# Reordering the two ends of the second layer in a one-core, two-layer transformer kernel

## What was changed

At the opening of the second layer, the middle part of the split is cut into a remainder and a cast, and DVE makes batch 0's remainder before it normalises batch 1. DVE, not ACT, copies batch 1's turned input out of PSUM. The split of batch 1 now comes ahead of batch 0's maxima, and the normalising of batch 2 behind the first four of them. POOL requests the gather of batch 3 after both low parts. SyncE and ACT issue batch 1's remaining stack loads ahead of batch 0's first rows of maxima.

At the end, DVE scales groups 0 and 1 of the first half, POOL group 2, and ACT group 3 (before: DVE 0, POOL 1, ACT 2 and 3). The second half's roots are taken in three pieces (4, 4 and 8 blocks) instead of four, ACT scales 3, 3, 3 and 2 blocks of its four groups (before 3 each), POOL the rest, and the last group is stored in two halves, the second from ACT.

```diff
-        ACT_BLOCKS = 3
+        ACT_BLOCKS = (3, 3, 3, 2)
+        def store(eng, g, pieces, piece):
+            n = GB // pieces
+            t = g * GB + (piece - 1) * n
+            eng.wait_ge(normed[g], piece)
+            eng.dma_start(out[t * P:(t + n) * P, :].rearrange("(j p) c -> p j c", p=P), result[:, t:t + n, :]).then_inc(stored, 16)
...
@@ sync: first_steps, stores @@
                 load_high_queries(1)
+                load_other_queries(1)
                 rows_to_stack(0, 0)
-                load_other_queries(1)
                 rows_to_stack(0, 1)
...
-            for g in range(HALVES * GROUPS):
-                sp.wait_ge(normed[g], 1)
-                sp.dma_start(out[g * W:(g + 1) * W, :].rearrange("(j p) c -> p j c", p=P),
-                             result[:, g * GB:(g + 1) * GB, :]).then_inc(stored, 16)
-            sp.wait_ge(stored, 16 * HALVES * GROUPS)
+            for g in range(HALVES * GROUPS - 1):
+                store(sp, g, 1, 1)
+            store(sp, HALVES * GROUPS - 1, 2, 1)
+            sp.wait_ge(stored, 16 * (HALVES * GROUPS + 1))
@@ scalar: first_steps, end @@
                 load_keys(0, 0)
-                x_out(1)
                 load_keys(0, 1)
...
                 values_out(0, 1)
-                maxima_out(0, 0)
                 load_keys(1, 1)
                 load_keys(1, 2)
+                maxima_out(0, 0)
                 values_out(0, 2)
...
-            scale_last(0, 2, range(0, 2))
+            scale_last(0, 3, range(0, 2))
             gelu3(RUNS - 1)
-            scale_last(0, 2, range(2, 4))
+            scale_last(0, 3, range(2, 4))
             tanh4(RUNS - 1)
-            scale_last(0, 3, range(GB))
             for g in range(GROUPS):
-                act.wait_ge(factor_step, 4 + 2 * (g + 1))
-                scale_last(1, g, range(ACT_BLOCKS))
+                act.wait_ge(factor_step, 4 + 2 * min(g + 1, 3))
+                scale_last(1, g, range(ACT_BLOCKS[g]))
+            store(act, HALVES * GROUPS - 1, 2, 2)
@@ vector: first_steps (lower_parts is remainder, then middle_part) @@
                 add_expert(1)
+                remainder(0)
                 second_input(1)
-                lower_parts(0)
+                middle_part(0)
+                dve.wait_ge(xT_ps, 2)
+                dve.tensor_copy(xT[1][:, :], ps_m[:, 0:N]).then_inc(xT_sb, 1)
                 add_expert(2)
-                second_input(2)
+                lower_parts(1)
                 for c in range(4):
                     maxima(0, c)
-                lower_parts(1)
+                second_input(2)
@@ vector: end @@
             last_factors(0, slice(GB, HB), 2, 2)
+            last_scale(1)
+            last_move(0, 1)
             dve.wait_ge(by_pool, 1)
-            last_move(0, 1)
+            last_move(0, 2)
             couple(5)
             variances(1)
             dve.wait_ge(by_act, 2)
-            last_move(0, 2)
-            for g in range(GROUPS):
-                last_factors(1, slice(g * GB, (g + 1) * GB), 3 + g, 4 + 2 * g)
-                if g == 0:
-                    dve.wait_ge(by_act, 3)
-                    last_move(0, 3)
-                else:
-                    dve.wait_ge(by_act, 3 + g)
-                    dve.wait_ge(by_pool, 1 + g)
-                    last_move(1, g - 1)
-            dve.wait_ge(by_act, 3 + GROUPS)
-            dve.wait_ge(by_pool, 1 + GROUPS)
-            last_move(1, GROUPS - 1)
+            last_move(0, 3)
+            last_factors(1, slice(0, GB), 3, 4)
+            last_factors(1, slice(GB, 2 * GB), 4, 6)
+            dve.wait_ge(by_act, 3)
+            dve.wait_ge(by_pool, 2)
+            last_move(1, 0)
+            last_factors(1, slice(2 * GB, HB), 5, 8)
+            for g in range(1, GROUPS):
+                dve.wait_ge(by_act, 3 + g)
+                dve.wait_ge(by_pool, 2 + g)
+                last_move(1, g, 1 if g < GROUPS - 1 else 2)
@@ gpsimd: first_steps, end @@
                 root2(1)
-                gather(3)
                 low_part(0)
                 root2(2)
                 low_part(1)
+                gather(3)
...
-            scale_last(0, 1, range(GB))
-            for g in range(GROUPS):
-                last_root(1, slice(g * GB, (g + 1) * GB))
-                if g > 0:
-                    scale_last(1, g - 1, range(ACT_BLOCKS, GB))
-            scale_last(1, GROUPS - 1, range(ACT_BLOCKS, GB))
+            scale_last(0, 2, range(GB))
+            last_root(1, slice(0, GB))
+            last_root(1, slice(GB, 2 * GB))
+            scale_last(1, 0, range(ACT_BLOCKS[0], GB))
+            last_root(1, slice(2 * GB, HB))
+            for g in range(1, GROUPS):
+                scale_last(1, g, range(ACT_BLOCKS[g], GB))
```

More of the change, by code:

```diff
@@ L2040, in divide, with remainder, middle_part @@
                                       rrep[:, :, j, :], ALU.mult).then_inc(divided, 1)
+            def remainder(b):
+                s = split.batch(b)
+                dve.wait_ge(hi_sb, b + 1)
+                at_least(dve, lo_sb, b)
+                s.did(dve.tensor_tensor(rest[:, :], ps_m[:, :], parts[b % 2][:, 0, :], ALU.subtract))
+            def middle_part(b):
+                s = split
+                s.wait()
+                s.did(dve.tensor_copy(parts[b % 2][:, 1, :], rest[:, :]))
+                s.end()
             def lower_parts(b):
                 if real(b):
[L2044 to L2050, removed]
+                    remainder(b)
+                    middle_part(b)
             def first_steps():
@@ L2203, in last_scale @@
             def last_scale(g):
-                dve.wait_ge(factor_step, 2)
+                dve.wait_ge(factor_step, 2 * g + 2)
                 for j in range(GB):
@@ L2209, in last_scale, with last_move @@
                 last.then_inc(by_self, 1)
-                dve.wait_ge(by_self, 1)
-            def last_move(s, g):
+                dve.wait_ge(by_self, g + 1)
+            def last_move(s, g, stored_apart=1):
                 for j in range(GB):
@@ L2216, in last_move @@
                                                     ALU.mult, ALU.add)
-                last.then_inc(normed[s * GROUPS + g], 1)
+                    if (j + 1) % (GB // stored_apart) == 0:
+                        last.then_inc(normed[s * GROUPS + g], 1)
             def last_step():
@@ L2378, in scale_last @@
             def scale_last(s, g, blocks):
-                pool.wait_ge(factor_step, 4 if s == 0 else 4 + 2 * (g + 1))
+                pool.wait_ge(factor_step, 4 if s == 0 else 4 + 2 * min(g + 1, 3))
                 for j in blocks:
```

## The computation

```python
x = _layernorm(x + _L0_attn_ref(x, ...))   # 16 heads of 8, RMS-normed q and k
x = _layernorm(x + _L0_ffn_ref(x, ...))    # top-1 router, 16 experts with a capacity
x = _layernorm(x + _L1_attn_ref(x, ...))   # 16 heads, causal, values of 64
x = _layernorm(x + _L1_ffn_ref(x, ...))    # 3 cycles of out = out + coupling * _twist(out)
```

```python
gf = _global_net(x.mean(axis=1, keepdims=True), ...)
out = x
for _ in range(3):
    tf = _coupling_net(out, ...)           # 128 -> 128 -> 64 -> 32 -> 1, GELU between, sigmoid
    coupling = 0.1 + adaptive_range * (0.7 * gf + 0.3 * tf - 0.5) * 2.0
    out = out + coupling * _twist(out)     # _twist permutes quarters of the channels, with signs
```

## The kernel as it stood

| what | value |
|---|---|
| time, median of 3 runs | 821.2 us (820.27 to 821.78) |
| profiled execution, its own time | 832.08 us |
| span of that profile | 830.4 us |
| busy share: PE, DVE, ACT, POOL | 93%, 63%, 56%, 37% |
| granted TensorE clock, mean | 0.981 |
| chain that ended last, largest parts | PE 41%, SPq 12%, DVE 7%, DMA 5% |
| second layer's first instructions | about 318 us |
| last DVE instruction ends | about 827.6 us |

### Profiler output for the unedited kernel

One profiled execution on the slowest core, in us unless ns is written; L12 is line 12 of the kernel. 1 busy time (PEld: TensorE's weight loads), 2 busy tenths in 40 slices (PEclk: granted clock), 3 DMA queues, 4 the chain that ended last, 5 costly groups with the idle time before them and its releaser, 6 DMA issues.

```text
span 830.4 us, 19969 instructions
## 1 busy us (share of the span) xinstructions
PE 775.0 (93%) x7472; PEld 442.4 (53%) x7472; DVE 521.8 (63%) x1400; ACT 464.3 (56%) x737; POOL 311.2 (37%) x466
## 2 busy tenths in 40 slices
PE   6899999999989997899999999999999999999992
PEld 4444444444667776455455555555556555556440
DVE  7488888886511113755766667764776666646556
ACT  3798898899322221364544445543554445554675
POOL 5134433443471004343442345432544323224505
PEclk9799999999999999999999999999999999999997
DMA  6344455433166542315542445414553234222003
GB/s 197 84 114 126 130 136 132 116 103 97 39 147 168 165 124 65 89 50 105 110 85 64 78 103 109 101 38 82 109 110 79 63 65 97 59 59 57 2 1 101
DMA packets 111740, 78.08 MB, mean 94 GB/s; under 512 B 12529, under 2 KB 103089, under 8 KB 111649
## 3 DMA queue, kind: packets, MB, share of 16 engines
q1 hardware_dynamic: 105088, 69.85, 35.1%
q0 software_dynamic: 3664, 5.70, 2.8%
q10 hardware_dynamic: 2896, 1.31, 0.6%
HBM read 37.86 MB, written 13.63 MB: 62 GB/s over the span
## 4 chain that ended last, share of the span: by engine, by line
PE 41%; SPq 12%; DVE 7%; DMA 5%; issue 4%; POOL 2%; ACT 1%; DVEq 0%; POOLq 0%
PE l_ps_v L1473 7%; PE l_ps_c L1446 6%; SPq L113 5%; SPq L115 5%; PE ex_ps_h L1067 5%; PE ex_ps_y L1086 4%; PE l_ps_d L1459 3%; DMA q_ring<-l_max_rows 3%; PE l_ps_v L1374 2%; DVE l_rden L2033 2%; PE l_by_query L1395 2%; DVE l_neg_max L2021 1%; PE l_by_key L1573 1%; PE l_by_query L1386 1%; PE l_by_key L1428 1%
## 5 line engine op out<-in xcount | busy, mean ns | idle before, releaser
L2021 DVE TENSOR_REDUCE l_neg_max<-l_by_query 128x6 bf16<-128x768 f32 x125 | 119.6, 957 | 119.1 <-PE l_by_query L1399 118.8
L2303 POOL TENSOR_SCALAR_AFFINE_SELECT l_probs<-l_probs 128x512 f32<-128x512 f32 x128 | 87.2, 681 | 195.6 <-ACT l_probs L1726 194.7
L1726 ACT ACTIVATE l_probs<-l_by_key 128x768 f32<-128x768 f32 x128 | 103.7, 810 | 69.2 <-PE l_by_key L1431 65.4
L557 ACT ACTIVATE l_probs<-l_ps_s,minus_bound 128x1024 f32<-128x1024 f32 x128 | 137.8, 1122 | 7.7 <-PE l_ps_s L399 5.8
L1446 PE MATMUL l_ps_c<-l_probs,l_values 128*64 128x256 f32 (+1 forms) x1024 | 111.9, 339 | 0.0
L1446 PEld LDWEIGHTS l_ps_c<-l_probs,l_values 128*64 128x64 f32 x1024 | 62.2, 136 | 38.8 <-issue 18.9
L414 PE MATMUL l_ps_o<-l_probs,l_vpad 128*32 128x256 f32 x1024 | 82.0, 393 | 0.2 <-ACT l_probs L557 0.2
L1747 ACT ACTIVATE l_values<-l_ps_v 128x512 f32<-128x512 f32 x63 | 37.6, 597 | 62.8 <-PE l_ps_v L1374 58.9
L1374 PE MATMUL l_ps_v<-w_v,l_xT 128*128 128x512 f32 x126 | 70.8, 644 | 0.0
L1473 PE MATMUL l_ps_v<-w_o,l_ctx 128*128 128x128 f32 x512 | 66.9, 285 | 0.0
L1473 PEld LDWEIGHTS l_ps_v<-w_o,l_ctx 128*128 128x128 f32 x512 | 60.9, 195 | 6.4 <-issue 6.2
(11 more groups left out here) (303 smaller groups left out, 1450.4 us busy)
## 6 DMA issues: line engine op xcount, KB each, us to landing
l_rrep<-rden_d SPq DMA_DIRECT2D x32, 512.0 KB
q_ring<-l_parts SPq DMA_DIRECT2D x192, 64.0 KB
k_ring<-l_parts SPq DMA_DIRECT2D x173, 64.0 KB
w_both<-in_L_ffn_w_dram SPq DMA_DIRECT2D x32, 256.0 KB, 3.3
disp_d<-zeros SPq DMA_DIRECT2D x8, 320.0 KB, 4.1
l_xin<-in_L_attn_x_dram SPq DMA_DIRECT2D x16, 128.0 KB, 2.7
l_xr<-in_L_attn_x_dram SPq DMA_DIRECT2D x16, 128.0 KB, 2.5
x_d<-l_x SPq DMA_DIRECT2D x16, 128.0 KB
```

The lines of the kernel that those rows point to most:

```text
L557: act.activation(probs[c % RING][:, :], ps_s[c % 2][:, :], ACT.Exp, bias=k["minus_bound"][:, :], scale=SCALE).then_inc(probs_sb, 1)
L1726: act.activation(probs[c % P_RING][:, :, 0:N + P], by_key[:, :, 0:N + P], ACT.Exp, scale=SCALE).then_inc(p_sb, 1)
L2021: dve.tensor_reduce(neg_max[:, :, half, :, h].rearrange("p a u -> p u a"), query_scores(b, c)[:, :, 0:3 * P].rearrange("p u (a q) -> p u a ...
L2303: pool.affine_select(out=corners, in_=corners, compare_op=ALU.is_ge, fill=0.0, base=0, pattern=[[0, 4], [1, P]], channel_multiplier=-1).th ...
```

## Expected

It took the second layer's ends to be bound by the chain of waits, the loop between by TensorE. About 1.7 us from the opening and 0.3 us from the last store made 2.0 us: 819.2 us, range 817.6 to 820.9.

## Timing with the edit

About level: a run takes 0.38% less time than it did.

| | before | after |
|---|---|---|
| median of 20 runs each, taken together | 823.68 us (820.27 to 827.13) | 820.29 us (817.19 to 825.46) |
| ratio, 95% interval | | 0.9962 (0.9947 to 0.9977), which is 3.1 us (1.9 to 4.4) |
| span of the profile | 830.35 us | 817.91 us |

The change made the kernel faster by 0.38%. The two profiles differ by 12.4 us, four times that, so their difference must be taken apart before anything is read from it. I cut both traces at the same five instructions: A, VectorE's first copy of the second layer; B, TensorE's first scores of batch 1; C, the start of the first half's last roots on GpSimd; D, the start of the second half's; and the end of the span.

The account below looks back on a forecast made before the run.

Parts of the forecast that it names:

- The low part ahead of the gather: Opening: with the later gather moved behind, GpSimd's low part begins near 331.9, bringing the first scores about 0.9 us earlier.
- the requests on SyncE: Opening: once the low part begins earlier, the DMA issues were expected to queue only a little.
- The early remainder and VectorE's copy: Opening: remainder drawn ahead of the second normalising, counted within the about 0.9 us to the first scores.
- Batch 1's split ahead of the maxima: Opening: the split moves into VectorE's idle time ahead of the scores, sparing the first maxima's transposes another 0.8 us.
- The end: End of the kernel: last factors 0.6 to 0.9 us earlier, compute end unmoved, about 0.3 us from the last store.
- the compute end: End of the kernel: stays near 827.6, since VectorE's last moves ended it already and now three crowd behind late roots.
- eight roots at once: GpSimd's last roots: taking eight blocks at once costs at most the 2.03 us of two.
- The roots: GpSimd's last roots at the end: the last factors come perhaps 0.6 to 0.9 us earlier.
- The halved store: End of the kernel: halving the last store gives about 0.3 us of the 2.8 us behind the compute end.
- A shift at the opening should pass through the loop whole.: Second layer: the long loop is bound by TensorE and untouched, so the opening's about 1.7 us carries through.
- The opening's term: Opening of the second layer: 0.9 us to the first scores and 0.8 us at the maxima, about 1.7 us.

## Afterwards

### Why the prediction was right in direction, and where its terms missed

It forecast 819.2 us, 2.0 us less than before; measured were 820.29 us against 823.68 us for before in the same comparison, 3.1 us less (1.9 to 4.4). That the time itself came out within 1.1 us of the forecast is partly luck: the forecast started from 821.2 us, the median of three runs, and 2.0 us off the later 823.68 us would have been 821.7 us. The main cause of the measured gain, as far as the traces show it, is the opening of the second layer: it is 1.45 us shorter, and the new end adds 0.45 us. The times agree with this but do not rank the two: with the opening's changes alone the kernel was 2.2 us faster (0.1 to 4.4), with the end's alone 1.8 us (0.2 to 3.5), more than the 0.45 us that its trace shows.

**The low part ahead of the gather, forecast 0.9 us.** Right cause, size too large. GpSimd made batch 0's low part only behind a request for a later gather. With that gather alone moved, the low part started 0.88 us sooner behind the high part, and the first scores came 6.45 us behind the start of the high part on ScalarE instead of 7.08 us: 0.63 us. In all six traces with the gather moved it was 6.37 to 6.45 us, in the five with the gather in its old place 7.06 to 7.68 us. The term was mis-sized because the requests on SyncE bind next, for which the forecast had allowed some 0.1 us. In the changed kernel the low part ended at 324.78 us, its load was requested at 325.57 us, and six requests in a row took 4.18 us.

**The early remainder and VectorE's copy.** They were taken as part of those 0.9 us. The remainder's early place started the low part 0.4 us sooner, and those 0.4 us went into waiting for SyncE: with the change the scores came 6.42 us behind the high part, with the gather alone moved 6.45 us. To the first scores of batch 1 it was 17.95 us with the early remainder and the copy, and 17.99 us without them, both times with batch 1's split in its old place. So the two gave nothing that can be seen.

**Batch 1's split ahead of the maxima, forecast 0.8 us.** Confirmed from both sides, as one move of the split and of batch 1's loads; their shares were not separated. From the first scores to the fifth maximum it is 6.07 us with the old order and 5.37 us with the new; put into the kernel before, the new order gave 5.37 us, and taken out of the changed kernel, the old gave 6.07 us: 0.70 us. Another 0.1 us comes behind it, where the first scores of batch 1 no longer wait 0.21 us for their loads; taken out of the changed kernel, the move costs 0.49 us there.

**Both together.** The gather's move alone left the opening only about 0.2 us shorter, because batch 1's loads then bound (a wait of 0.43 us); the split's move alone gave 0.8 us; together they gave 1.45 us. The prediction added the terms to 1.7 us and did not see that one needs the other.

**The end.** Here one step failed: the compute end was forecast to stay. It came 0.31 us earlier, 8.10 us behind the last roots' start instead of 8.41 us, since GpSimd's one-block scaling between the roots took 0.46 us instead of 0.72 us and eight roots at once 1.63 us, where the forecast allowed 2.03 us. The roots were done 1.25 us earlier instead of the 0.6 to 0.9 us forecast, so the twelve last moves started sooner than reckoned. The halved store was forecast at 0.3 us and gave 0.15 us: with the store whole again the stretch behind the last instruction was 2.75 us, with it halved 2.59 us. The opening's term was 0.25 us too large and the end's 0.15 us too small, so the forecast's 2.0 us lies close to the 1.9 us seen in the traces partly because two misses offset each other.

**"A shift at the opening should pass through the loop whole."** The traces can neither confirm nor refute this to a microsecond, because the untouched loop scatters by more. From the first scores of batch 1 to the first half's last roots it took 458.6 to 461.9 us in the six traces with batch 1's split ahead of the maxima (mean 460.3) and 459.6 to 464.1 us in the five without (mean 462.4). The means suggest a further gain of some 2 us, but the ranges overlap, and the old opening with an added delay had 459.6 us. The changed kernel with its opening delayed by 1.5 us was still 2.2 us faster than before (-0.2 to 4.5). So 1.9 us of the gain are shown where they arise. That lies at the lower edge of the measured interval. Whether the rest, about 1.2 us, is scatter or a loop that the new opening really eases stays open.

**What the scatter is made of.** At one point of the loop a late store, and the loads behind it, stopped TensorE in ten of the eleven traces, and in nine of them its clock fell behind that. The changed kernel, and the kernel with the opening's changes alone, in the same stretch of the loop (columns: us, busy us of PE, PEld, DVE, ACT, POOL with counts, PEclk, DMA share, GB/s):

```profile
553.00:556.00 3.00, 3.00 (x38) 1.47 (x34) 2.57 (x4) 1.89 (x3) 1.02 (x2) 1.00 1.19 212
556.00:559.00 3.00, 1.31 (x15) 0.59 (x16) 1.66 (x3) 0.72 (x2) 0.00 (x0) 0.90 0.29 56
559.00:562.00 3.00, 3.00 (x17) 2.29 (x16) 0.00 (x0) 0.69 (x1) 0.64 (x1) 0.53 0.00 0
```

```profile
553.00:556.00 3.00, 3.00 (x39) 1.48 (x38) 2.43 (x4) 2.00 (x3) 2.29 (x3) 1.00 0.97 196
556.00:559.00 3.00, 3.00 (x28) 1.64 (x28) 1.73 (x2) 1.41 (x2) 0.70 (x2) 1.00 0.02 3
559.00:562.00 3.00, 3.00 (x37) 2.22 (x39) 1.04 (x2) 0.91 (x2) 0.19 (x2) 1.00 0.00 0
```

In the first, TensorE was busy for 1.31 of 3 us and then ran at 0.53 of its clock; in the second it did not stop and kept the full clock. The chain of waits of the changed kernel leads back to one store:

```profile
542.13 3.59 DMA rden_d<-l_rden
...
555.87 0.66 SPq L1290
556.57 1.73 DMA q_ring<-l_max_rows
558.34 0.39 PE l_by_key L1434 x2
```

```profile
558.34 0.39 PE L1434 MATMUL l_by_key<-q_ring,k_ring 64*128 64x256 bf16 x2 [1.69 <-DMA q_ring<-l_max_rows]
```

The store of the reciprocals took 3.59 us to land, and 3.4 to 4.0 us in all ten traces, where the median of its sixteen turns is 1.7 us; in the trace without the stop SyncE's next request followed that store's by 1.75 us. What makes it late at this place was not tested. Between it and the rows of maxima stand fifteen requests of some 0.6 us on the same queue, so the rows came late and TensorE waited 1.69 us. The batch with this event took 28.5 us in the changed kernel and 30.1 us in the kernel with the new end alone, where the batches ahead of it take 25.1 to 26.2 us (each from high part to high part). Over the eleven traces this one batch took 25.1 to 31.2 us. Its mean is 28.0 us with batch 1's split ahead of the maxima and 29.8 us without, so nearly all of the 2 us between the two means of the loop lies in it; between the kernel before (28.7 us) and the changed one it is 0.2 us.

### What to carry to other kernels

When a wait for a load is the target, look at what the queue that issues it is doing: here a 1.3 us earlier input gave 0.66 us, because six requests of 0.6 to 0.9 us stood in line. Look for idle time of an engine ahead of a chain: moving batch 1's split there gave 0.7 us, while the early remainder, which only shortened a link of the chain, gave nothing that can be seen. But check what waits next, since two moves here gave 0.2 and 0.8 us alone and 1.45 us together. And cut two traces at the same instructions before comparing their spans: 12.4 us of difference held 1.9 us of the change's own.

### What the runs showed of the hardware

- TensorE's granted clock fell to the 1.2 GHz level (0.50 to 0.53 in the rows above) behind waits of only 1.5 to 3.4 us in the middle of a busy loop. It happened at the same place in nine of the eleven traces; in the kernel with the opening's changes alone TensorE did not stop there, and the clock stayed. In the changed kernel with the added delay it stopped for 1.83 us and the clock stayed all the same, so a wait of this length is not always followed by a fall.
- The time of a plain run tends to go with the clock it was granted, though not strictly: of the changed kernel's twenty runs the shortest, 817.19 us, had a mean clock of 0.984, the longest, 825.46 us, 0.977, but one of 821.05 us had 0.978.
- The store of the reciprocals usually landed after 1.7 us; at one and the same place of the program it took 3.4 to 4.0 us in ten of the eleven traces.
- A root of 4 columns takes GpSimd 1.0 us, of 8 columns 1.63 us, so fewer and larger pieces are cheaper in sum.
- GpSimd's scaling of one block took 0.72 us between the roots of the kernel before and 0.46 us in the changed one, for the same 128x128 numbers. Where VectorE was idle it took 0.45 us (four in 1.76 us from 814.46 in the trace before); in the last stretch of that trace, with VectorE's moves beside it, 0.59 to 0.72 us. That the moves slow it would fit, but one scaling of the changed kernel with 0.3 us of moves beside it took 0.45 us too, and no run tested it.
